# First attention layer: fp32 scores on two row tiles of 64 rows in place of stacked bf16 parts

**Trace summary.** How to read it: one execution, slowest core, us unless ns; L and a number is a source line. 1 busy time by engine, 2 the same in 40 slices (tenths; PEclk the granted TensorE clock), 3 DMA queues, 4 the chain that set the end, 5 groups by cost and what they waited for, 6 DMA issues and landing times.

```text
span 3802.9 us, 53767 instructions
## 1 busy us (share of the span) xinstructions
PE 2761.0 (73%) x16837; PEld 1267.0 (33%) x16837; DVE 2525.2 (66%) x7028; ACT 1649.7 (43%) x1861; POOL 764.5 (20%) x626
## 2 busy tenths in 40 slices
PE   2766967679676787678776687866978569685696
PEld 1142342423424234242242423333333333323334
DVE  4776566855668556676567765777657766667664
ACT  1463524635245353364433544335544445344352
POOL 0331013300133001430023301233012320123200
PEclk8887978879788898888988888887988779898698
DMA  3001010010100101001010010100101000010000
GB/s 91 18 4 31 5 45 6 1 34 1 45 6 1 34 1 45 6 1 34 1 45 6 4 32 1 45 6 10 26 1 46 6 16 20 1 45 1 21 14 6
DMA packets 64725, 72.57 MB, mean 19 GB/s; under 512 B 18672, under 2 KB 37744, under 8 KB 64432
## 3 DMA queue, kind: packets, MB, share of 16 engines
q1 hardware_dynamic: 64432, 68.95, 7.6%
HBM read 10.03 MB, written 4.19 MB: 4 GB/s over the span
## 4 chain that ended last, share of the span: by engine, by line
issue 55%; DVE 14%; PE 13%; POOL 9%; ACT 4%; SPq 4%; DMA 0%; DVEq 0%; POOLq 0%; ACTq 0%
SPq L335 4%; DVE maps L926 3%; PE ps L1242 2%; PE ps L1212 2%; PE ps L1256 2%; ACT maps L561 2%; PE ps L1193 2%; PE ps L1202 1%; POOL rstd L405 1%; DVE maps L1101 1%; PE ps L1309 1%; DVE maps L896 1%; POOL arena L460 1%; POOL arena L457 1%; POOL arena L461 1%
## 5 line engine op out<-in xcount | busy, mean ns | idle before, releaser
L1023 DVE CUSTOM_DVE_ANT_0 junk<-ps,block_n 128x512 bf16<-128x512 f32 x1024 | 664.9, 685 | 373.4 <-issue 368.3
L594 ACT ACTIVATE maps<-ps 128x1024 f32<-128x1024 f32 x512 | 522.8, 1024 | 428.6 <-PE ps L1381 426.6
L1360 PE MATMUL ps<-arena 96*128 96x512 bf16 x1024 | 426.3, 420 | 107.6 <-DMA arena<-ones_b 80.7
L548 ACT ACTIVATE parts<-maps,sd 128x1024 bf16<-128x1024 f32 x384 | 412.2, 1138 | 210.4 <-DVE maps L896 204.5
L926 DVE SCALAR_TENSOR_TENSOR maps<-ps,limit_t 128x1024 f32<-128x1024 f32 x256 | 307.7, 1202 | 190.0 <-PE ps L1242 189.8
L405 POOL TENSOR_TENSOR rstd<-mv,neg_half 128x4 f32<-128x4 f32 x96 | 95.7, 1011 | 1627.8 <-DVE mv L772 1627.8
L1379 PE MATMUL ps<-arena 97*128 97x512 bf16 x1024 | 400.2, 391 | 19.1 <-ACT arena L584 18.2
L561 ACT ACTIVATE maps<-maps 128x1024 f32<-128x1024 f32 x256 | 270.6, 1057 | 306.4 <-DVE maps L926 306.4
L1381 PE MATMUL ps<-block_t,neg_ident_b 128*128 128x512 bf16 x1024 | 398.6, 389 | 0.0
L1242 PE MATMUL ps<-arena 128*128 128x512 bf16 (+1 forms) x1024 | 302.7, 425 | 84.4 <-DMA arena<-parts 84.3
L1324 PE MATMUL ps<-arena,maps 128*128 128x102 bf16 x4096 | 253.9, 216 | 112.2 <-DVE maps L899 62.1
(11 more groups left out here) (227 smaller groups left out, 4120.7 us busy)
## 6 DMA issues: line engine op xcount, KB each, us to landing
arena<-parts SPq DMA_DIRECT2D x192, 128.0 KB, 2.4
arena<-parts SPq DMA_DIRECT2D x768, 32.0 KB, 2.0
maps<-in_adj SPq DMA_DIRECT2D x1, 4096.0 KB, 12.8
xin<-in_x SPq DMA_DIRECT2D x8, 512.0 KB, 4.0
arena<-parts SPq DMA_DIRECT2D x64, 64.0 KB, 2.0
out_x<-xr SPq DMA_DIRECT2D x8, 512.0 KB, 3.3
wqkv<-in_L_gnn_w_qkv SPq DMA_DIRECT2D x1, 192.0 KB, 5.0
ffn<-in_L_gnn_w SPq DMA_DIRECT2D x2, 64.0 KB, 3.6
```

Source lines behind the costliest of these rows:

```text
L548: sign_ready.by(act.activation(sign[:, k % 4, :], src, ACT.Sign, bias=sd[:, jt, nh + h:nh + h + 1]))
L594: p2_ready.by(act.activation(maps[:, n % 4, :].rearrange("p (a n) -> p a n", a=2), ps[:, 2 * (n % 2):2 * (n % 2) + 2, :], ACT.Exp))
L1023: nat_used.by(ve.tensor_tensor_reduce(junk[:, n % 3, :], ps[:, 6 + n % 2, :], block_n[:, it, half * HALF:(half + 1) * HALF], 1.0, -3.0e38, ...
L1360: nat_ps.by(pe.matmul(ps[:, 6 + n % 2, :], stq[0:K2, h, it * P:(it + 1) * P], stk[0:K2, h, half * HALF:(half + 1) * HALF], start=True, sto ...
```

**Old kernel.**

| | us |
|---|---|
| time, median of 3 runs | 3806.13 (3805.41 to 3807.65) |
| the profiled execution: its own time | 3804.66 |
| the profiled execution: its span | 3802.9 |
| PE busy (TensorE matmul) | 2761.0 (73%) |
| DVE busy (VectorE) | 2525.2 (66%) |
| ACT busy (ScalarE) | 1649.7 (43%) |
| POOL busy (GpSimd) | 764.5 (20%) |

**Task.**

```python
h = jnp.maximum(_layernorm(x, axis=-1), 0.0)
x = x + _L0_gnn_ref(h, adj, ...)
...
def _L0_gnn_ref(x, adj_matrix, Wq, bq, Wk, bk, Wv, bv, Wo, bo, gamma, beta):
    ...
    q = (x @ Wq.T + bq).reshape(B, N, H, Dh).transpose(0, 2, 1, 3)
    k = (x @ Wk.T + bk).reshape(B, N, H, Dh).transpose(0, 2, 1, 3)
    v = (x @ Wv.T + bv).reshape(B, N, H, Dh).transpose(0, 2, 1, 3)
    ...
    scores = jnp.einsum('bhnd,bhjcd->bhnjc', q, kc) / jnp.sqrt(jnp.asarray(Dh, dtype=q.dtype))
    scores = jnp.clip(scores, -10.0, 10.0)
    scores = jnp.where(mask == 0, jnp.asarray(-10.0, scores.dtype), scores)
    attn = jax.nn.softmax(scores, axis=-1)
    ctx = jnp.einsum('bhnjc,bhjcd->bhnd', attn, vc)
    out = ctx @ Wo.T + bo + x        # then a layer norm with gamma and beta
```

**Change tried.** Queries and keys of the first layer stay fp32, and are written by ScalarE alone: the queries once, the keys twice, each time with the rows of two of the four heads scaled to zero. A contraction over 64 rows that hold two heads then gives the scores of one of them. A step n now covers one half of the queries (512) for two heads, on the two row tiles of 64 rows, each with a bank of its own, where before it covered one head and all 1024 queries. The VectorE passes for the lower parts, the stacks of the first layer and their DMA copies are gone; the clip reads its limit for one half twice; denominators and values go by halves of the queries, and each pair waits for the two exponentials that it reads.

```diff
@@ -37,9 +37,7 @@
 CLIP = 10.0
 
 
-TERMS0 = [[(0, 0), (0, 1), (1, 0), (0, 2)], [(2, 0), (1, 1), (1, 2)]]
 TERMS2 = [(0, 0), (0, 1), (1, 0), (0, 2), (2, 0), (1, 1)]
-K0 = [len(t) * DH0 for t in TERMS0]
 K2 = len(TERMS2) * DH1
 AHEAD = [3, 3, 3, 3, 2, 2, 0, 0]
 POOL_SPLIT = 5
...
@@ -157,7 +156,8 @@
         step = maps[:, 0:4, :].rearrange("p t n -> p (t n)").bitcast(BF16).rearrange("p (t n) -> p t n", n=N)
         sbc = maps[:, 4:6, :]
         resid = maps[:, 0:2, :]
-        resid0 = (hT[:, :], flat(bufc[:, :, :]))
+        qk0 = parts[:, :, :, :].rearrange("p a b n -> p (a b n)").bitcast(F32).rearrange(
+            "p (u n) -> p u n", u=3)
         ctx2 = maps[:, 4:8, :].rearrange("p t (s n) -> p (t s) n", n=HALF)
         sign = parts[:, :, :, :].rearrange("p a b n -> p (a b) n")[:, 0:4, :]
         F1 = DH1 + 1
...
@@ -316,24 +315,6 @@
             sp.wait_ge(set_pool.sem, 14)
             x_landed.by(sp.dma_start(xin[:, :, :], x_v[0]), 16)
 
-            def stacks0(b, ahead, side):
-
-                sp.wait_ge(parts_ready.sem, parts_ready.next(b, ahead, side + 1))
-                for h in range(H0):
-                    for t, pair in enumerate(TERMS0[0]):
-                        src = parts[h * DH0:(h + 1) * DH0, side, :, :]
-                        first = pair[side]
-                        if t < len(TERMS0[1]):
-
-                            gap = TERMS0[1][t][side] - first
-                            src = (src[:, first:first + gap + 1:gap, :] if gap
-                                   else src[:, first:first + 1, :].broadcast_to([DH0, 2, N]))
-                            dst = (stq, stk)[side][t * DH0:(t + 1) * DH0, 2 * h:2 * h + 2, :]
-                        else:
-                            src = src[:, first, :]
-                            dst = (stq, stk)[side][t * DH0:(t + 1) * DH0, 2 * h, :]
-                        stack[h].by(sp.dma_start(dst, src), 16)
-
             def batch(b, last):
 
                 if not last:
...
@@ -352,14 +333,9 @@
                     if (h, high) == (0, False):
                         ones_row.by(sp.dma_start(stk[K2:K2 + 1, :, :],
                                                  ones_b[0:1, :].unsqueeze(1).broadcast_to([1, H1, N])), 16)
-                if not last:
-                    stacks0(b, 1, 0)
-                    stacks0(b, 1, 1)
                 sp.wait_ge(x_done.sem, x_done.at(b, 2))
                 x_stored.by(sp.dma_start(out_v[b], xr[:, :, :]), 16)
 
-            stacks0(0, 0, 0)
-            stacks0(0, 0, 1)
             if B > 1:
                 with sp.Fori(0, B - 1) as b:
                     batch(b, False)
@@ -503,10 +479,11 @@
                     actT.by(act.copy(hT[:, half * HALF:(half + 1) * HALF], ps[:, 6 + half, :]))
 
             def early_high_parts(b, ahead):
-                for u in range(2):
-                    act.wait_ge(qk_ps.sem, qk_ps.next(b, ahead, u + 1))
-                    part_h.by(act.activation(parts[:, u, 0, :].rearrange("p (a n) -> p a n", a=2),
-                                             ps[:, 2 * u:2 * u + 2, :], ACT.Identity, bias=bcol[:, u:u + 1]))
+                for u in range(3):
+                    act.wait_ge(qk_ps.sem, qk_ps.next(b, ahead, min(u, 1) + 1))
+                    part_h.by(act.activation(qk0[:, u, :].rearrange("p (a n) -> p a n", a=2),
+                                             ps[:, 2 * min(u, 1):2 * min(u, 1) + 2, :], ACT.Identity,
+                                             bias=zeroed[:, 2 * u:2 * u + 1], scale=zeroed[:, 2 * u + 1:2 * u + 2]))
 
             def batch(b, last):
                 def norm_relu(c):
@@ -666,6 +643,13 @@
             seq(ve.tensor_scalar(wqkv[:, 0:D], wqkv[:, 0:D], DH1 ** -0.5, None, ALU.mult))
             seq(ve.tensor_scalar(bcol[:, 0:1], bcol[:, 0:1], DH0 ** -0.5, None, ALU.mult))
 
+            seq(ve.memset(zeroed[:, 1:2], 1.0))
+            for n in range(4):
+                for u in range(2):
+                    seq(ve.memset(zeroed[n * DH0:(n + 1) * DH0, 3 + 2 * u:4 + 2 * u], float(n % 2 == u)))
+            for u in range(3):
+                seq(ve.tensor_tensor(zeroed[:, 2 * u:2 * u + 1], bcol[:, min(u, 1):min(u, 1) + 1],
+                                     zeroed[:, 2 * u + 1:2 * u + 2], ALU.mult))
             ve.wait_ge(set_act.sem, 4)
             seq(ve.tensor_scalar(tm[:, 0, 5, 0:1], beta_c, 0.0, None, ALU.max))
             seq(ve.tensor_tensor(tm[:, 0, 6, 0:1], tm[:, 0, 5, 0:1], tm[:, 0, 2, 0:1], ALU.add))
@@ -720,17 +704,6 @@
                 v_ready.by(ve.tensor_tensor(
                     v0[:, :, :, :], ps[:, 4:6, :].rearrange("p a (t h f) -> p (a t) h f", h=H0, f=DH0), bv,
                     ALU.add))
-
-            def early_low_parts(b, ahead, u):
-
-                ve.wait_ge(part_h.sem, part_h.next(b, ahead, u + 1))
-
-                ve.wait_ge(qk_ps.sem, qk_ps.next(b, ahead, 2))
-                acc = ps[:, 2 * u:2 * u + 2, :].rearrange("p a n -> p (a n)")
-                early_link(b, ahead, 3 + 2 * u, ve.scalar_tensor_tensor(
-                    resid0[u], acc, bcol[:, u:u + 1], parts[:, u, 0, :], ALU.add, ALU.subtract))
-                early_link(b, ahead, 4 + 2 * u, ve.tensor_copy(parts[:, u, 1, :], resid0[u]))
-                parts_ready.by(ve.tensor_tensor(parts[:, u, 2, :], resid0[u], parts[:, u, 1, :], ALU.subtract))
 
             def batch(b, last):
                 chain[0] = 0
@@ -806,7 +779,7 @@
                 def low_parts():
 
                     for u in range(2):
-                        ve.wait_ge(part_h.sem, part_h.at(b, 2 + u + 1))
+                        ve.wait_ge(part_h.sem, part_h.at(b, 3 + u + 1))
                         acc = ps[:, 2 * u:2 * u + 2, :].rearrange("p a n -> p (a n)")
                         link(ve.tensor_tensor(resid[:, u, :], acc, parts[:, u, 0, :], ALU.subtract))
                         link(ve.tensor_copy(parts[:, u, 1, :], resid[:, u, :]))
@@ -923,9 +896,11 @@
                     ve.wait_ge(s0_ready.sem, s0_ready.at(b, n + 1))
                     if c >= 2:
                         ve.wait_ge(pv0.sem, pv0.at(b, c - 1))
+                    half = h // 2
                     clip_ready.by(ve.scalar_tensor_tensor(
-                        maps[:, n % 8, :], ps[:, 2 * (n % 2):2 * (n % 2) + 2, :].rearrange("p a n -> p (a n)"),
-                        -CLIP, limit_t[:, c, :], ALU.max, ALU.min))
+                        maps[:, n % 8, :].rearrange("p (a n) -> p a n", a=2), ps[:, 2 * (n % 2):2 * (n % 2) + 2, :],
+                        -CLIP, limit_t[:, c, half * HALF:(half + 1) * HALF].unsqueeze(1).broadcast_to([P, 2, HALF]),
+                        ALU.max, ALU.min))
                     if c and h == 1:
                         inverted = invert(c - 1)
                     if c and h == 2:
@@ -1100,9 +1075,6 @@
                         early_values(b, 1)
                     step_ready.by(ve.scalar_tensor_tensor(maps[:, jt, :], gam3, ew[:, 1, jt, 0:1], mask_t[:, jt, :],
                                                           ALU.max, ALU.mult))
-                if not last:
-                    early_low_parts(b, 1, 0)
-                    early_low_parts(b, 1, 1)
                 ve.wait_ge(t3_ps.sem, t3_ps.at(b, 1))
                 acc3 = ps[:, 4:8, 0:2 * F3].rearrange("p a (t f) -> p a t f", f=F3)
                 inverse = mark(ve.reciprocal(rden[:, 0:NT].rearrange("p (a t) -> p a t", a=4), acc3[:, :, :, D]))
...
@@ -1227,35 +1197,31 @@
                     top_ps.by(pe.matmul(ps[:, 7, 0:nh], ones[0:nh, 0:P], dmdiag[0:nh, 0:nh], start=True, stop=True))
 
 
-                pe.wait_ge(parts_ready.sem, parts_ready.at(b, 2))
+                pe.wait_ge(part_h.sem, part_h.at(b, 3))
                 pe.wait_ge(v_ready.sem, v_ready.at(b, 1))
 
                 def scores0(n):
 
-                    c, h = n // H0, n % H0
-                    if c == 0:
-                        pe.wait_ge(stack[h].sem, stack[h].at(b, 32 * len(TERMS0[0])))
+                    c, half, pair = n // H0, n % H0 // 2, n % 2
                     if n >= 2:
                         pe.wait_ge(clip_ready.sem, clip_ready.at(b, n - 1))
-                    for half in range(2):
-                        for s in range(2):
-                            ins = pe.matmul(ps[:, 2 * (n % 2) + half, :],
-                                            stk[0:K0[s], 2 * h + s, c * P:(c + 1) * P],
-                                            stq[0:K0[s], 2 * h + s, half * HALF:(half + 1) * HALF],
-                                            start=(s == 0), stop=(s == 1))
+                    for e in range(2):
+                        rows = slice(2 * e * DH0, 2 * (e + 1) * DH0)
+                        ins = pe.matmul(ps[:, 2 * (n % 2) + e, :], qk0[rows, 1 + pair, c * P:(c + 1) * P],
+                                        qk0[rows, 0, half * HALF:(half + 1) * HALF], start=True, stop=True)
                     s0_ready.by(ins)
 
+                def exp0(c, half, h):
```

(39 more changed lines are left out.)

**After the run.** Run time stayed within half a per cent, up by 0.38%.

The changed kernel took 3823.54 us (median; 3812.97 to 3828.4), the kernel before 3807.51 us beside it: a ratio of 1.0038, 95% interval 1.0029 to 1.0048. It is slower by 0.4%, where 2% faster was forecast.

The account below looks back on a forecast made before the run. The prediction saw two limits: the wait at a batch's start and the chunk loop of VectorE's clips and TensorE's slots. Savings of 6.3 + 2 + 1 = 9.3 us in 8 batches, about 74 us, gave 3732 us, range 3690 to 3785.

Parts of the forecast that it names:

- the chunk: Steady part: denominators wait for two exponentials only, so a chunk of 8.90 us takes 0.3 us less, 2 us per batch.
- the ring of one chunk: Steady-part loop from transpose through second clip behind it (4.46 us) and four TensorE slots to the next inversion: 8.6 us.
- its two terms: Chunk loop: 4.46 us from transpose to end of the second clip behind it, and four TensorE slots of 1.0 us.
- The last chunk: End of each batch: the last chunk gains 1 us more.
- The entry: Batch start: with parts and copies gone, first denominators at 566.5 instead of 572.78, 6.3 us saved per batch.
- The row tiles: Score slots: two fp32 matmuls on separate row tiles overlap, so that a slot stays 1.0 us.
- The warning: Score slots: row tiles one after the other would make a slot 1.8 us, a chunk 11.2, the kernel about 3880 us.

**Why the prediction was wrong.**

**The main cause.** The change was forecast to save 74 us and cost 16 us (3823.54 against 3807.51 us). What ate the gain is the order in which TensorE now takes denominators and values. Values come a slot pair earlier in a chunk, before ScalarE has copied the values of the chunk before out of PSUM, and denominators end a slot pair later, so that VectorE inverts them later. With TensorE's old order put back in the changed kernel, and nothing else, it took 3721.69 us, about 102 us less (the kernel before, timed beside each, differs by 2.7 us between the two rounds). With the new order kept and ScalarE's copy moved ahead of the fourth exponential, it took 3750.83 us, about 73 us less; so most of the loss is the wait for that copy. The other 29 us lie in the rest of the order: with the copy moved ahead a chunk still took 8.76 us, with the old order 8.22, and the 0.54 us between them are two score matmuls a chunk that waited for VectorE's clips around the later inversion (they started 2.38 and 2.27 us after the scores before them, where 2.05 is a pair of slots without a wait).

**The step that failed: the chunk.** The prediction made the ring of one chunk from VectorE's chain (4.46 us from the transpose to the end of the second clip behind it) and four slots of TensorE of 1.0 us, and expected 8.6 us, 0.3 us less than before (its two terms add up to 8.46 us; it does not say where the other 0.14 us come from). It left out the branch through ScalarE: fourth exponential, then the copy, then the new values. The code shows that wait; in the trace of the kernel before no idle time stood before the values, since there they came behind both denominators. After the change a chunk took 9.69 us, 0.79 us more than before. With the copy moved ahead it took 8.76 us, 4.49 us from the transpose to the end of the second clip behind it and 4.27 us for the four slots: the ring that the prediction had drawn sets the chunk once that branch is gone.

**The last chunk.** One microsecond less was forecast for each batch. Instead TensorE waited 3.65 us there for the same copy, and the stage from the last clip to the output projection grew by 16.6 us over 8 batches. With the copy moved ahead, that stage fell 8.4 us below the kernel before, about 1.05 us a batch. That is the size that was forecast, but the prediction gave no reason for it.

**The entry: the mechanism right, the size partly by luck.** The wait for the copies was to go, for 6.3 us a batch, 50 us in all; it went, and 59.6 us came. In the later batches the saving was 5.65 us on average, from two errors that nearly cancel. VectorE stood idle for 1.82 us between the old batch's last addition and its first clip, at the turn of the loop, where the prediction had put about 0.1 us; and from the first clip to the first denominators it took 5.74 us, where the prediction had put 6.8. In the first batch, where no older batch ran beside the parts and copies, about 20 us were saved, which the prediction had not counted apart.

**The row tiles: right.** The warning was that the two row tiles might run one after the other, with 1.8 us for a score slot. They overlap: in the trace with the old order put back the two tiles of a slot start 7 ns apart, and a slot of two fp32 matmuls on 64 rows each took 1.06 us until the next matmul started, where full-height fp32 matmuls followed each other at 0.86 us in the kernel before. The Trainium skill, "TensorEngine Tiling (Array Packing)", section "Tiling Modes", says that different tiles can load weights and multiply in parallel; this trace agrees, with its 7 ns and 1.06 us. The same page's section "Performance Considerations" warns that tiling speeds up TensorE but not the way out of PSUM, which may then set the time. No run here shows it in that form: TensorE got no faster (a pair of slots took 2.05 us, where it had taken 1.97), and the copy out of PSUM, 0.99 us before and after, came to set the time through the order of instructions alone.

**What stays open.** The stage from the output projection to the next layer's masked sums grew by 12.7 us over 8 batches. The guess that the 3.65 us wait brings this about, and the clock that falls at its end, does not hold: from the last clip to the output projection the granted clock averaged 0.67 to 0.82 in the batches of the changed kernel and 0.89 to 1.00 with the old order put back, and there the stage stayed 12.5 us longer than before all the same. It is not the fp32 scores alone either: with the new order alone in the kernel before, scores still bf16, the stage took 378.8 us. Over the stage the granted clock averaged 0.65 before, 0.62 in the changed kernel and 0.61 with the copy ahead or the old order back. The first matmuls do not explain it: in the first 4 us of the output projection the clock averaged 0.70 before and 0.75 with the copy moved ahead, and there the stage was still 12.1 us longer. Why the clock is lower over the whole stage was not traced.

**What to carry to other kernels.**

Before an order on an in-order engine is changed, list for every moved instruction all its waits, those too that end nothing in the profile before: a wait that was always over in time becomes the limit when its instruction moves forward. Draw the ring through all engines, and put work that frees a buffer (here a 0.99 us copy) ahead of work that nobody waits for yet. And when a change holds two parts, a new form of the matmul and a new order, time them apart: here the kernel with the new form and the old order took 3721.69 us against 3804.81 us for the kernel before beside it, 83 us gained, and the new order took about 100 us away again.

**What the runs showed of the hardware.**

Short waits that come back in each round can cost more than their sum. In the kernel before with the new order alone, TensorE stood idle for 2.3 to 2.4 us in each chunk of 10.7 us; after three of these waits the granted clock fell, to a mean of 0.77 over the next 54 us, and a chunk grew to 13.6 us. TensorE's waits before the denominators grew from 64.3 to 149.5 us in all, the kernel by 250 us. In the changed kernel waits of 0.86 us in chunks of 9.7 us left the clock at full. Two fp32 matmuls of 512 columns on row tiles of 64 rows cost 1.06 us together, with the change to the column tiles behind them, so a slot gave two results of 128x512 for 0.20 us more than one full-height fp32 matmul took (0.86 us from start to start). A 64-row matmul alone was not timed.
